# Constant products on TensorE at 20 waits between the stages of a two-attention, two-MoE kernel, with loads, sends and table loads reordered there

### What does this kernel compute?

```python
x = x + attn_a(layernorm(x))     # (8, 256, 256); 32 query heads, 8 key heads of 8, rope, causal softmax
x = x + ffn(layernorm(x))        # 32 experts of 128, top 4 of 32, capacity 512 rows, plus a shared expert
x = x + attn_b(layernorm(x))     # 16 heads, latent keys and queries with rms norms, rope on half a head
x = x + ffn(layernorm(x))        # the same weights again

def ffn(h):
    x = rmsnorm(h) * norm_w
    scores = softmax(x @ gate_w.T); topk_w, topk_ids = top_k(scores, 4)
    ...                          # rows sorted by expert, 8192 of them, dropped over capacity
    eo = (silu(g) * u) @ w2      # g, u = split(rows @ w13[expert])
    return h + scatter_add(eo * topk_w) + (silu(x @ shared_gate) * (x @ shared_up)) @ shared_down
```

### Which lines change?

`keep_busy` multiplies the identity by 512 columns of constants, n times, into a PSUM bank that nothing reads then. It is called ahead of 20 waits of TensorE. Beside that, loads from the scratch are merged by broadcast reads (3 query loads into 1, 9 key loads into 3), the transpose "T1" of the first batch takes an earlier slot, GpSimd's long memset comes behind the first root, the maxima of the first batch are loaded earlier, slots are worked out ahead of the shared expert's addition, in the second attention the scatters of the batch before the last are spread differently, and three small activations at the stages' starts load ScalarE's tables.

```diff
+def keep_busy(nc, g, free, n):
+    for _ in range(n):
+        nc.tensor.matmul(free, g.const("ident"), g.consts[:, 0:512], start=True, stop=True)
...
 class Route:
-    def tensor(self, pe):
+    def tensor(self, pe, free, idle):
+        keep_busy(nc, g, free, idle[0])
         pe.wait_ge(self.totalled, 1)
         nc.tensor.matmul(ps[:, 0:E], g.ones[:], g.totals[:], start=True, stop=True).then_inc(self.counted, 1)
+        keep_busy(nc, g, free, idle[1])
         pe.wait_ge(self.owned, 1)
...
         last.then_inc(self.turned, 1)
+        keep_busy(nc, g, free, idle[2])
...
 def attention_a
+    IDLE = {("T0", 0): 3, ("T1", 0): 6, ("Rt", B - 1): 18, ("G0", B - 1): 1, ("P", B - 1): 4, ("D", B - 1): 1}
+    def slots_of(t):
+        return {**{v: name for v, name in SLOTS_OF.items() if name != "T1"}, 8: "T1"} if t == -1 else SLOTS_OF
...
             def load_queries(b, half):
-                for n in range(SPLIT):
-                    sp.dma_start(q_t[n * 24:n * 24 + 24, b % 2, heads], rows(b)[:, heads]).then_inc(q_loaded[half][b % 2], 16)
+                every = rows(b)[:, heads].rearrange("(n r) h t -> n r h t", n=1).broadcast_to([SPLIT, SPLIT * DA, HA // 2, T])
+                sp.dma_start(q_t[0:KROWS, b % 2, heads], every).then_inc(q_loaded[half][b % 2], 16)
             def load_keys(b):
                 for n in range(SPLIT):
-                    for i in range(SPLIT):
-                        at = n * 24 + i * DA
-                        sp.dma_start(k_t[at:at + DA, b % K_RING], rows(b)[n * DA:n * DA + DA, HA:NQK]).then_inc(k_loaded[b % K_RING], 16)
+                    part = rows(b)[n * DA:n * DA + DA, HA:NQK].rearrange("(i r) h t -> i r h t", i=1).broadcast_to([SPLIT, DA, GA, T])
+                    sp.dma_start(k_t[n * SPLIT * DA:(n + 1) * SPLIT * DA, b % K_RING], part).then_inc(k_loaded[b % K_RING], 16)
...
+                if t == 0:
+                    load_maxima(t, 0)
...
-            nc.gpsimd.memset(k_t[64:KROWS + 1].rearrange("p s g t -> p (s g t)"), -1.0).then_inc(keys_made, 1)
-            pool.wait_ge(keys_made, 1)
...
                         root(t + 3)
+                        if t == FIRST:
+                            pool.wait_ge(root_ready, 1)
+                            nc.gpsimd.memset(k_t[64:KROWS + 1].rearrange("p s g t -> p (s g t)"), -1.0).then_inc(keys_made, 1)
+                            pool.wait_ge(keys_made, 1)
...
             pe.wait_ge(consts_loaded, 16)
+            keep_busy(nc, g, ps_s[:, 0], 6)
...
                 if n == 0:
+                    keep_busy(nc, g, ps_s[:, 0], 18 if b == 0 else 0)
...
                     if name:
+                        keep_busy(nc, g, ps_s[:, 0], IDLE.get((name, b), 0))
                         work(name, b)
...
-            route.tensor(pe)
+            route.tensor(pe, ps_s[:, 0], (4, 7, 12))
...
-            act.wait_ge(zeros_made, 1)
+            act.wait_ge(globals_made, 1)
+            nc.scalar.activation(warm[:], g.minus_half[:], ACT.Exp)
...
                         if v == 19:
+                            router.slots(dve, t - 3)
+                        if v == 21:
                             router.add_shared(dve, t - 3, ps_w[:, bank_of["D", t - 3]], left[bank_of["D", t - 3]])
-                        if v == 21:
-                            router.slots(dve, t - 3)
...
 def attention_b
+    IDLE = {("X", 0): 9, ("T", 0): 5, ("M0", 0): 1, ("Rt", B - 1): 20, ("G", B - 1): 1, ("P", B - 1): 5}
+    def sends_at(t, v):
+        if t == B:
+            return {5: (0,), 9: (1,), 12: range(2, 2 * TOPK)}.get(v, ())
+        return (v - 5,) if 5 <= v < 5 + 2 * TOPK else ()
...
                         if name:
+                            keep_busy(nc, g, ps_o[:] if t < 0 else ps_s[:, 1], IDLE.get((name, b), 0))
                             work(name, b)
...
-            route.tensor(pe)
+            route.tensor(pe, ps_s[:, 1], (4, 7, 12))
...
+            nc.scalar.activation(warm[:], g.minus_half[:], ACT.Exp)
             prepare.scalar(act)
...
 def ffn_experts
+            keep_busy(nc, g, ps_o[:, 1], 6)
             for t in range(BLOCKS + 2):
                 if t < BLOCKS:
-                    turn(t)
                     if t % RING == 0:
                         owners[t // RING] = table_lap(pe, g.owner, registers, t // RING, E - 1)
+                    turn(t)
...
+            nc.scalar.activation(warm[:], g.minus_half[:], ACT.Silu)
```

More of the change, by code:

```diff
@@ L659, in attention_a @@
     FIRST, LAST = -3, B + 4
-    order = [(t, name) for t in range(FIRST, LAST) for v, name in SLOTS_OF.items() if 0 <= t - BEHIND[name] < B]
+    IDLE = {("T0", 0): 3, ("T1", 0): 6, ("Rt", B - 1): 18, ("G0", B - 1): 1, ("P", B - 1): 4, ("D", B - 1): 1}
+    def slots_of(t):
+        return {**{v: name for v, name in SLOTS_OF.items() if name != "T1"}, 8: "T1"} if t == -1 else SLOTS_OF
+    order = [(t, name) for t in range(FIRST, LAST) for v, name in sorted(slots_of(t).items()) if 0 <= t - BEHIND[name] < B]
     bank_of = {(name, t - BEHIND[name]): n % 2 for n, (t, name) in enumerate(order)}
@@ L665, in work_at @@
     def work_at(t, v):
-        if v not in SLOTS_OF:
+        if v not in slots_of(t):
             return None, None
-        b = t - BEHIND[SLOTS_OF[v]]
-        return (SLOTS_OF[v], b) if 0 <= b < B else (None, None)
+        b = t - BEHIND[slots_of(t)[v]]
+        return (slots_of(t)[v], b) if 0 <= b < B else (None, None)
     def slot_before(t, v):
@@ L694, in attention_a @@
         w_qkv, w_o, zeros = m.sb("w_qkv", [P, KD, WQKV]), m.sb("w_o", [P, KD, D]), m.sb("zeros", [P, DW])
+        warm = m.sb("warm", [P, 1])
         ident_b, future_b = m.sb("ident_b", [P, P], BF16), m.sb("future_b", [P, P], BF16)
@@ L771, in _ @@
                     if t >= 1:
-                        sp.wait_ge(q_loaded[1][(t + 1) % 2], 16 * SPLIT * ((t - 1) // 2 + 1))
+                        sp.wait_ge(q_loaded[1][(t + 1) % 2], 16 * ((t - 1) // 2 + 1))
                     sp.dma_start(scratch[(t + 1) % 2].rearrange("(i p) t -> p i t", p=P), parts_t[:]).then_inc(stored, 16)
@@ L777, in _ @@
                     load_queries(t + 1, 0)
-                if 0 <= t < B:
+                if 0 < t < B:
                     load_maxima(t, 0)
@@ L868, in maxima @@
                 if n == 0:
-                    pe.wait_ge(k_loaded[b % K_RING], 16 * SPLIT * SPLIT * (b // K_RING + 1))
+                    keep_busy(nc, g, ps_s[:, 0], 18 if b == 0 else 0)
+                    pe.wait_ge(k_loaded[b % K_RING], 16 * SPLIT * (b // K_RING + 1))
                 if n in (0, HALF):
-                    pe.wait_ge(q_loaded[n // HALF][b % 2], 16 * SPLIT * (b // 2 + 1))
+                    pe.wait_ge(q_loaded[n // HALF][b % 2], 16 * (b // 2 + 1))
                 group, c = n // 3, min(n % 3, 1)
@@ L963, in bulk @@
                 n = (t - 1) * 6 + v // 4
+                if n == 0 and v % 4 == 3:
+                    act.wait_ge(zeros_made, 1)
                 if 1 <= t <= 3 and v % 4 == 3 and n < CLEARS:
@@ L1400, in step @@
                         router.rms_root(pool, t - 1)
-                    if 5 <= v < 5 + 2 * TOPK and 0 <= t - 2 < B:
-                        router.send(pool, t - 2, v - 5)
+                    if 0 <= t - 2 < B:
+                        for n in sends_at(t, v):
+                            router.send(pool, t - 2, n)
             for t in range(FIRST, LAST):
```

### What did one profiled run look like?

The page is one execution under the profiler, slowest core; times in us unless marked ns, Lnnn a source line. Parts: engine busy times, 40 slices in busy tenths (PEclk is TensorE's granted clock), DMA queues, the critical chain, the costliest instruction groups (busy, mean ns, idle before and its releaser), DMA issues. The chain is left out here.

```text
span 1267.4 us, 24602 instructions
## 1 busy us (share of the span) xinstructions
PE 1089.4 (86%) x6892; PEld 806.0 (64%) x6892; DVE 854.0 (67%) x2732; ACT 670.4 (53%) x1875; POOL 615.3 (49%) x750
## 2 busy tenths in 40 slices
PE   4588999999835999967899999999999826899978
PEld 2344555555325999953577777777777625799965
DVE  4565788887344766635768778787776535777758
ACT  2155777776612444424667677776877712344421
POOL 3123457667753000033565676777654744566630
PEclk8688999999967999978999999999999957999989
DMA  3367774453337565521100133131300133655544
GB/s 115 89 198 210 234 212 119 134 164 103 120 124 233 167 176 170 173 67 34 30 28 8 51 114 97 59 105 51 104 22 22 43 120 112 188 158 153 144 172 175
DMA packets 118580, 151.99 MB, mean 120 GB/s; under 512 B 13506, under 2 KB 103358, under 8 KB 117296
## 3 DMA queue, kind: packets, MB, share of 16 engines
q1 hardware_dynamic: 77360, 86.67, 23.0%
q0 software_dynamic: 14944, 37.64, 9.0%
q10 hardware_dynamic: 26144, 26.12, 6.5%
HBM read 78.35 MB, written 76.07 MB: 122 GB/s over the span
## 5 line engine op out<-in xcount | busy, mean ns | idle before, releaser
L1813 PE MATMUL f_experts_ps_g<-f_experts_rows_t,f_experts_stage 128*128 128x128 f32 x1536 | 207.7, 279 | 1.0 <-DVE f_experts_act_t L1883 0.5
L1813 PEld LDWEIGHTS f_experts_ps_g<-f_experts_rows_t,f_experts_stage 128*128 128x128 f32 x1536 | 191.1, 195 | 2.1 <-issue 0.9
L1377 POOL TENSOR_SCALAR g_w<-g_w,b_share 128x256 f32<-128x256 f32 x128 | 133.1, 1040 | 105.9 <-DVE b_share L1652 103.9
L1517 ACT ACTIVATE g_w<-b_ps_s,b_peak 128x256 f32<-128x256 f32 x256 | 119.4, 472 | 105.0 <-DVE b_peak L1659 104.1
L1108 DVE TENSOR_REDUCE a_row_max<-a_ps_m 128x2 bf16<-128x512 f32 (+1 forms) x192 | 129.5, 683 | 49.5 <-PE a_ps_m L880 48.5
L1009 ACT ACTIVATE a_probs<-a_ps_s 128x512 f32<-128x512 f32 x192 | 113.7, 603 | 80.4 <-PE a_ps_s L848 80.0
L1370 POOL DMA_INDIRECT b_got<-results,g_slot_out x64 | 69.4, 1085 | 170.4 <-POOLq L139 157.6
L815 POOL TENSOR_SCALAR_AFFINE_SELECT a_probs<-a_probs 128x512 f32<-128x512 f32 x128 | 85.9, 678 | 105.7 <-ACT a_probs L1009 104.9
L1416 PE MATMUL b_ps_s<-b_k_t,b_weights_q_t 128*128 128x256 f32 x512 | 134.2, 384 | 0.0
L1858 POOL DMA_INDIRECT chosen<-f_experts_res,f_experts_target x96 | 97.7, 1018 | 71.5 <-issue 48.6
L1839 ACT COPY f_experts_rows_t<-f_experts_ps_t 128x256 f32<-128x256 f32 x192 | 71.5, 372 | 113.6 <-PE f_experts_ps_t L1804 113.3
(11 more groups left out here) (317 smaller groups left out, 2444.6 us busy)
## 6 DMA issues: line engine op xcount, KB each, us to landing
slots_in<-a_zeros ACTq DMA_DIRECT2D x16, 1040.0 KB, 6.0
f_experts_rows<-slots_in SPq DMA_DIRECT2D x96, 130.0 KB, 2.3
f_experts_rows<-slots_in SPq DMA_DIRECT2D x96, 128.0 KB, 2.3
results<-f_experts_res SPq DMA_DIRECT2D x96, 128.0 KB, 2.2
g_w<-a_scratch SPq DMA_DIRECT2D x48, 192.0 KB
g_w<-in_w ACTq DMA_DIRECT2D x4, 2048.0 KB, 9.7
chosen<-b_zeros SPq DMA_DIRECT2D x8, 1024.0 KB
store_got<-chosen SPq DMA_DIRECT2D x8, 1024.0 KB, 10.6
```

The costliest lines, as they stand in the source:

```text
L1377: nc.gpsimd.tensor_scalar(probs[:, n % PROBS, 0], probs[:, n % PROBS, 0], share[:, n % SMALL, 0:1], None, ALU.mult).then_inc(p_scaled, 1)
L1517: last = nc.scalar.activation(probs[:, n % PROBS, c], ps_s[:, n % 2, c * T:(c + 1) * T], ACT.Exp, bias=peak[:, n % SMALL, c:c + 1], accum_ ...
L1813: last = nc.tensor.matmul(ps_g[:, j % 2, half * P:(half + 1) * P], stage[:, j % STAGES, k, half * INNER:(half + 1) * INNER], rows_t[:, j % ...
```

### How long did it take before?

| what | before |
|---|---|
| median of 3 runs (lowest to highest) | 1271.98 us (1269.98 to 1273.62) |
| the profiled execution: its time, its span | 1269.22 us, 1267.4 us |
| mean granted TensorE clock | 0.932 |
| TensorE busy | 1089.4 us (86%) |
| VectorE, ScalarE, GpSimd busy | 854.0, 670.4, 615.3 us |

### What was predicted before the run?

TensorE was taken as nearly full over most of the span, so the change acts only in the seams, where the fillers' price decides. Start, exits, second attention's start and load waits sum to about +14 us: 1286 us, range 1252 to 1302.

### Did it help?

The kernel now needs 6.2% more time.

| what | before | after |
|---|---|---|
| median of 4 runs each (lowest to highest) | 1272.8 us (1269.98 to 1274.45) | 1351.99 us (1349.94 to 1354.89) |
| ratio, 95% interval | | 1.0625 (1.0596 to 1.0655) |
| the profiled execution: its time, its span | 1269.22 us, 1267.4 us | 1349.94 us, 1348.1 us |
| mean granted TensorE clock | 0.932 | 0.957 |
| TensorE busy | 1089.4 us (86%) | 1218.3 us (90%) |

The account below looks back on a forecast made before the run.

Parts of the forecast that it names:

- shorter load waits -2: Last term of the forecast sum: TensorE would wait less for loads across the kernel, a gain of 2 us.
- What a filler costs: Each filler in a row was estimated at 0.85 to 0.9 us, from one fp32 product with 512 columns.
- That fillers outlast their waits: Fillers can't be stopped when input arrives: eighteen, about 15.5 us, before a 6.2 us wait; twenty, about 17, before 13.3.
- +16 us forecast for fillers, clock and reorderings outside the loads: The forecast's terms at the start, both exits and the second attention's start, without the load waits: +16 us.
- to the first maxima: At the kernel's start: fillers add 5 us, the clock gives back 3.
- first exit, to the first expert block: Leaving the first attention: +9 us at the transposes, +4 at the end, +3 in routing, less 8 for clock and slots.
- experts, and second attention to the same positions: At the start of the second attention, a gain of 2 us.
- second exit, to the second experts' first block: Leaving the second attention: +4, +6 and +3 us, less 5.
- a wait of 11.9 us: TensorE's wait before the first expert rows, at most 11.9 us, faced by twelve plus six fillers around a stage's end.
- The 10.7 us wait: TensorE's wait before the first maxima, 10.7 us in the kernel before, with eighteen fillers set ahead of it.
- The strongest way to the other side: Longer waits hide the fillers; clock, earlier key transpose, merged loads and sends gain some 20 us, near 1250; faster: 0.28.

### Why was the prediction right in direction and wrong in size?

The main cause of the 79 us is double, about half each. The merged loads of the first attention cost 39 to 44 us: 39.4 with the fillers in place (1352.0 against 1312.6 with separate loads), 43.5 without them (1309.8 against 1266.3), 44.2 in the kernel before with that edit alone (1316.7 against 1272.5). The fillers cost 42 to 46 us: 42.2 with merged loads (1352.0 against 1309.8), 46.3 with separate ones (1312.6 against 1266.3). Everything else in the change wins 6.2 us (1266.3 against 1272.5). The direction came out as forecast, by fillers that outlast their waits; but half of the loss came from a term that had been counted as a gain.

**The step that failed first: "shorter load waits -2".** The prediction counted the merging of 3 query loads into 1 and of 9 key loads into 3 as a gain of 2 us. A merged load reads its three copies with the copies as the outermost dimension, and then 3 of the 16 DMA engines carry it: the DMA share is 0.19, at 80 GB/s, where only such a load runs. The small load of row maxima stands behind it in the queue, and TensorE waits for that 33.2 us in all, up to 8.5 at once, against 8.8 us with separate loads. The stretch from the first maxima (the products whose row maxima are taken) to the positions of the last batch but one took 351.1 us with merged loads and 314.9 with separate ones, fillers in both. Of these 36.2 us more TensorE is idle for 27.9; for the other 8.3 it is busy, at a granted clock of 0.90 in place of 0.95. The rest of the cost lies at the start, where without fillers the first maxima came 6.8 us later with merged loads (43.7 against 37.0). With rows outermost and copies inside, in as many transfers and bytes, the share reached 0.80 at 233 GB/s, that stretch took 303.2 us and the kernel 1304.8 us. So the dimension's order is the cause, not the merging. The diff shows the shape `[3, 24, ...]`; the prediction gave it no price.

The Trainium skill states this rule under "DMA: Bandwidth & Descriptors", in "Rules for kernel authors": a leading broadcast of c copies, c under 16, keeps the whole transfer on at most c engines. The trace agrees, with 0.19 for c = 3.

**What a filler costs was right at the full clock, and short below it.** It was put at 0.85 to 0.9 us. Twenty in a row at a granted clock of 1.00 took 17.33 us, 0.87 each. Eighteen took 17.36 and 17.39 us, not the 15.5 forecast, as they began at a clock of 0.50.

**That fillers outlast their waits was right, and is shown.** The input of the last batch's transposes was ready some 12 us (first attention) and 7.5 us (second) before the fillers let them start. With 68 fillers cut to their waits in place of 156 the kernel took 1257.2 us, against 1312.6 with all of them and the same separate loads.

**The second step that failed is the size of that: +16 us forecast for fillers, clock and reorderings outside the loads; the fillers alone cost 42 to 46, and with the reorderings' 6.2 us taken off it is 36 to 40.** By stretches of the profiled executions, in us:

| stretch | forecast | change against before | fillers alone, with merged loads | fillers alone, with separate loads |
|---|---|---|---|---|
| to the first maxima | +2 | +7.9 | +7.0 | +13.2 |
| to the positions of the last batch but one | 0 | +42.5 | -1.0 | +0.3 |
| first exit, to the first expert block | +8 | +15.5 | +17.5 | +15.6 |
| experts, and second attention to the same positions | -2 | +4.6 | +3.3 | +4.6 |
| second exit, to the second experts' first block | +8 | +11.9 | +15.4 | +15.4 |
| the rest | 0 | -1.7 | -3.0 | -2.1 |

In the exits the part that was most undersized is the end, from the last scatter to the first expert block: it grew by 8.4 us in the first exit (forecast 4) and by 9.0 in the second (forecast 6). Eighteen fillers had been set against a wait of 11.9 us. That wait began before the scatters were through; in the change fillers of the routing stood ahead of it up to then, and TensorE came to the last twelve at 442.30, 0.2 us behind the issue of the last scatter. What was left is some 8 us (8.3 without fillers), and the eighteen, with the change of stage between them, took 16.4. The first exit's transposes came 12.1 us later, against 9 forecast. From these to the first scatter it went from 15.5 to 10.5 us, and that is the forecast: 3 us for fillers in the routing, less 8 for clock and reordered slots.

At the start the forecast was 5 us for the fillers less 3 for the clock; the fillers cost 7.0, and the stretch behind gave back 1.0. The 10.7 us wait that they were set against was there (10.55 with merged loads and no fillers), but only because the merged loads lengthened it: with separate loads the reordered first batch had left 3.75 us, and eighteen fillers cost 13.2. At the start of the second attention a gain of 2 us had been forecast. But nine fillers stand there before a wait of 5.4 to 6.0 us: from the last expert product to the first transposes of that attention it takes 21.1 us without fillers, 25.9 in the change and 30.0 with separate loads. The rest of that passage gave back only 1.5 and 4.3 of this.

**The strongest way to the other side** was that the fillers hide in longer waits, near 1250 us. They do not as written; cut to size and with separate loads they nearly do, at 1257 us. The same passage counted merged loads as a gain, and as written these cost 39 to 44 us.

### What carries over to other kernels?

Before a load is merged by a broadcast read, look at which dimension comes outermost in the source, and afterwards at the DMA share of a stretch in which it runs alone: here 0.19 stood for 3 of 16 engines. The wait that results can be put down to a small load behind it in the queue. Fillers that hold the clock must be counted against the shortest wait that the finished kernel has at that place, not against the wait of the kernel before: fillers ahead of it or an earlier load can shorten it, as here from 11.9 to some 8 us and from 10.7 to 3.75, and what outlasts the wait is added. And price what the clock gives back by the TensorE work that is truly on the chain behind the wait: from the transposes to the first scatter the fillers gave back 2.9 to 3.2 us in the first exit and 0.8 in the second.

### What did the runs show of the hardware that had not been expected?

Merged loads with rows outermost gave a shorter first attention than separate loads too: 303.2 us against 314.9 from the first maxima to the positions of the last batch but one, in one profiled execution each, both with all fillers. The times of the kernels (1304.8 and 1312.6 us) don't settle a gain: their ratios to before are 1.0259 (1.0200 to 1.0318) and 1.0295 (1.0245 to 1.0346).

The same nine fillers at the start of the second attention took 7.99 us in the change and 10.98 in the kernel with separate loads, where the granted clock was 0.58 in the 5 us around their middle:

```profile
593.16 10.98 PE L173 MATMUL b_ps_o<-g_consts 128*128 128x512 f32 x18 [3.02 <-ACT b_weights_wvo L1274]
```

```profile
595.00:600.00 5.00, 5.00 (x8) 2.07 (x7) 0.00 (x0) 0.00 (x0) 0.70 (x1) 0.58 0.10 28
```

Both stood behind the same idle 3.02 us, and in the change the granted clock was 1.00 all through the nine. Why it differed is not shown. A count of fillers is no fixed time: it is longer where they begin at the low clock.
